# Cross attention with a table per layer for the places of maxima tiles, preparation pieces, evacuations and the turn

**Profile.** One profiled execution on the slowest core, in us unless ns is written; L12 is line 12 of the kernel. 1 busy time (PEld: TensorE's weight loads), 2 busy tenths in 40 slices (PEclk: granted clock), 3 DMA queues, 4 the chain that ended last, 5 costly groups with the idle time before them and its releaser, 6 DMA issues. The chain is left out here.

```text
span 5608.5 us, 168125 instructions
## 1 busy us (share of the span) xinstructions
PE 4687.2 (84%) x72434; PEld 2927.4 (52%) x72434; DVE 3878.7 (69%) x7814; ACT 2923.3 (52%) x4527; POOL 1466.7 (26%) x1189
## 2 busy tenths in 40 slices
PE   4858888889887676999999987888586799999987
PEld 2624555555553453555555553564363355555554
DVE  5547888888874554888888863555554688888883
ACT  2324666666664332666666663215323366666664
POOL 1024444444410103333333310000201333333320
PEclk6668999999998566999999998999766799999998
DMA  3425555555520436666666630540241555666640
GB/s 82 67 65 170 183 156 166 179 159 168 176 89 12 86 50 185 192 188 195 198 199 202 196 99 16 185 154 1 62 72 46 177 184 184 193 189 197 195 130 17
DMA packets 481664, 766.00 MB, mean 137 GB/s; under 512 B 144922, under 2 KB 381882, under 8 KB 468538
## 3 DMA queue, kind: packets, MB, share of 16 engines
q1 hardware_dynamic: 462394, 741.14, 44.5%
q10 hardware_dynamic: 18528, 14.11, 1.1%
HBM read 465.48 MB, written 287.75 MB: 134 GB/s over the span
## 5 line engine op out<-in xcount | busy, mean ns | idle before, releaser
L1295 DVE TENSOR_REDUCE maxima<-ps 100x1 f32<-100x482 f32 (+1 forms) x4608 | 2719.4, 649 | 654.0 <-PE ps L1136 643.2
L1250 ACT ACTIVATE probs<-ps 128x800 f32<-128x800 f32 (+1 forms) x2304 | 1784.9, 834 | 538.8 <-PE ps L1159 536.5
L1136 PE MATMUL ps<-kst,qst 48*100 48x482 bf16 (+1 forms) x4608 | 1256.4, 407 | 147.3 <-DVE maxima L1295 77.0
L1347 POOL TENSOR_TENSOR kparts<-kf,zero 128x512 bf16<-128x512 f32 (+2 forms) x448 | 545.1, 1217 | 1950.9 <-ACT kf L1222 1911.4
L1176 PE MATMUL ps<-probs,vals 128*9 128x100 f32 x36864 | 1039.0, 254 | 6.0 <-ACT probs L1250 1.1
L1176 PEld LDWEIGHTS ps<-probs,vals 128*9 128x9 f32 x36864 | 751.4, 92 | 262.3 <-issue 173.2
L1159 PE MATMUL ps<-qst,kst 51*128 51x100 bf16 x18432 | 698.1, 209 | 48.9 <-ACT probs L1250 24.0
L1136 PEld LDWEIGHTS ps<-kst,qst 48*100 48x100 bf16 x4608 | 402.8, 123 | 607.4 <-DVE maxima L1295 391.6
L1159 PEld LDWEIGHTS ps<-qst,kst 51*128 51x128 bf16 x18432 | 526.9, 97 | 331.3 <-issue 189.1
L1228 ACT ACTIVATE vals<-ps 128x512 f32<-128x512 f32 (+1 forms) x288 | 161.9, 562 | 488.7 <-PE ps L1119 488.7
L1113 PE MATMUL ps<-ctxT,perm_wk_L 128*128 128x512 f32 (+1 forms) x576 | 304.3, 631 | 58.6 <-DVE maxima L1295 32.6
(11 more groups left out here) (260 smaller groups left out, 4521.3 us busy)
## 6 DMA issues: line engine op xcount, KB each, us to landing
kst<-ctx_k_stack SPq DMA_DIRECT2D x96, 2888.0 KB
ctx_k_stack<-kparts SPq DMA_DIRECT2D x192, 541.5 KB
ctx_k_stack<-kparts SPq DMA_DIRECT2D x192, 361.0 KB
ctok<-in_ctx_dram SPq DMA_DIRECT2D x64, 704.0 KB
ctx_k_stack<-kparts SPq DMA_DIRECT2D x192, 180.5 KB
ctx_turned<-ctxT SPq DMA_DIRECT2D x32, 722.0 KB
cT<-ctx_turned SPq DMA_DIRECT2D x32, 722.0 KB, 5.6
ctxT<-ctx_turned SPq DMA_DIRECT2D x32, 722.0 KB
```

Source lines behind the costliest of these rows:

```text
L1136: nc.tensor.matmul(ps[0:N, at:at + w], g.qst[s][row0:row0 + CROWS, j, :], g.kst[s][row0:row0 + CROWS, j, a:a + w], start=True, stop=True). ...
L1250: nc.scalar.activation(probs[kt % 2][hf][0:kts[kt], :].rearrange("p (k n) -> p k n", k=2), src, ACT.Exp).then_inc(exp_done, 1)
L1295: nc.vector.reduce_max(maxima[:, col:col + 1], ps[0:N, at:at + widths[c]], AX.X).then_inc(m_read, 1)
L1347: return nc.gpsimd.tensor_tensor(out, src, g.zero[0:src.shape[0], 0:1].to_broadcast(list(src.shape)), ALU.add)
```

**Starting point.**

| | before |
|---|---|
| median of 3 runs | 5607.03 us (5595.89 to 5628.0) |
| profiled execution | 5610.3 us, its span 5608.5 us |
| granted TensorE clock, mean of the span | 0.881 |
| TensorE matmul busy | 4687.2 us (84%) |
| TensorE weight load busy | 2927.4 us (52%) |
| VectorE busy | 3878.7 us (69%) |
| ScalarE busy | 2923.3 us (52%) |
| GpSimd busy | 1466.7 us (26%) |

**Reference program.**

```python
# layer 0; layers 1 and 3 have the same form without the norm of the context
q_c = _ln(x) @ W_qc + b_qc
kv_c = _ln(context) @ W_kvc + b_kvc
k_c, v_c = jnp.split(kv_c, 2, axis=-1)          # (32, 1444, 128) each, split into 16 heads of 8
c_attn_w = jax.nn.softmax(jnp.einsum('bhqd,bhsd->bhqs', q_c, k_c) * scale, axis=-1)
c_attn_out = jnp.einsum('bhqs,bhsd->bhqd', c_attn_w, v_c)
x = x + c_attn_out.transpose(0, 2, 1, 3).reshape(B, N, H) @ W_cproj + b_cproj
```

**Change tried.** A `Plan` per kind of context replaces the fixed order. `scores[kt]` and `values[kt]` say how many maxima tiles follow the scores and the value matmuls of step kt. `early` and `late` hold pieces that stand ahead of and behind the value matmuls, each as (name, maxima tiles behind it, place of its evacuation on ScalarE): place 0 is between the two exponentials of the step, 1 behind the second, 2 behind the first exponential of the next step. The ring's table is made from the order that results, with two slots of the ring left out at the indices of `skips`. `out` says behind which maxima tile VectorE copies the output. The turn stands in step 7 instead of 8. The number of matmuls, reductions, exponentials and evacuations stays as it was.

```diff
--- before.py
+++ after.py
@@ -961,18 +961,54 @@
         return Batch(self.i, u, self.lag)
-def ring_tables(kt_tiles, skips):
+class Plan:
+    def __init__(self, scores, values, early, late, skips, out):
+        self.scores, self.values, self.early, self.late, self.skips, self.out = scores, values, early, late, skips, out
+    def tiles(self):
+        x, made = 0, []
+        for kt in range(len(self.scores)):
+            for name, n in ([(None, self.scores[kt])] + [p[:2] for p in self.early.get(kt, ())]
+                            + [(None, self.values[kt])] + [p[:2] for p in self.late.get(kt, ())]):
+                made += ([name] if name else []) + list(range(x, x + n))
+                x += n
+        return made
+    def preps(self, kt):
+        return [p for p in self.early.get(kt, ()) + self.late.get(kt, ()) if p[0] != "turn"]
+PLANS = {
+    "normed": Plan((2, 0, 2, 2, 2, 0, 2, 1, 1, 0, 0, 2), (2, 2, 1, 1, 2, 2, 2, 1, 2, 2, 2, 1),
+                   {2: (("V2", 2, 1),), 4: (("K0", 2, 1),), 5: (("K1", 2, 1),)},
+                   {0: (("V0", 2, 1),), 1: (("V1", 1, 1),), 2: (("T0", 1, 1), ("T1", 1, 1), ("T2", 2, 1)),
+                    5: (("K2", 1, 1),), 7: (("turn", 0, 1),)}, (5, 6), 3),
+    "raw": Plan((2, 0, 0, 2, 3, 0, 1, 0, 2, 2, 2, 2), (3, 2, 1, 1, 2, 2, 1, 1, 1, 1, 2, 1),
+                {1: (("V0", 1, 0), ("V1", 2, 1)), 2: (("V2", 2, 0),), 5: (("K1", 2, 0),), 7: (("turn", 0, 2),)},
+                {2: (("T0", 1, 1), ("T1", 2, 1)), 3: (("T2", 1, 1), ("K0", 1, 1)), 6: (("K2", 2, 1),)}, (6, 7), 4),
+    "kept": Plan((2, 1, 1, 0, 2, 0, 3, 0, 2, 2, 2, 2), (2, 2, 3, 2, 3, 2, 2, 1, 1, 1, 2, 1),
+                 {1: (("V1", 2, 1),), 3: (("V2", 2, 0),), 7: (("K2", 0, 1), ("turn", 0, 2))},
+                 {0: (("V0", 2, 1),), 3: (("K0", 2, 1),), 5: (("K1", 1, 1),)}, (0, 1), 3),
+}
+def ring_tables(tiles, skips):
     place, at = {}, 0
     order = []
-    for kt, tiles in enumerate(kt_tiles):
-        for tile in tiles:
-            if tile in skips:
-                at += 1
-            place[tile] = at
-            order.append(tile)
+    for i, tile in enumerate(tiles):
+        if i in skips:
             at += 1
+        place[tile] = at
+        order.append(tile)
+        at += 1
     assert at % 3 == 0
     older = {}
     for tile in order:
@@ -1001,20 +1037,17 @@
     S1 = 6 if kept else 9
     CUTS = [(0, S)] if normed else [(0, BANK), (BANK, 2 * BANK), (2 * BANK, S)]
     ST_BANK, O_BANK, RING = 0, 4 * BANK, 5 * BANK
-    TURN_KT = 8
     K_RUNS = ((0, 3), (3, 2), (5, 1))
     KW = 16 * 2 * len(K_RUNS)
     Q_SLOTS = ((0, 3), (3, 2), (5, 1))
-    if kept:
-        PREPS = {0: ("V0",), 1: ("V1",), 3: ("V2",), 4: ("K0",), 6: ("K1",), 7: ("K2",)}
-        PREP_INDEX = {"K0": 0, "K1": 1, "K2": 2, "V0": 3, "V1": 4, "V2": 5}
-    else:
-        PREPS = {1: ("V0", "V1"), 2: ("V2", "T0"), 3: ("T1", "T2"), 4: ("K0",), 5: ("K1", "K2")}
-        PREP_INDEX = {"T0": 0, "T1": 1, "T2": 2, "K0": 3, "K1": 4, "K2": 5, "V0": 6, "V1": 7, "V2": 8}
-    ring_of = lambda kt: ([4 * kt, 4 * kt + 1, 4 * kt + 2, 4 * kt + 3] + (["turn"] if kt == TURN_KT else [])
-                          + list(PREPS.get(kt, ())))
-    place, older = ring_tables([ring_of(kt) for kt in range(KT)], skips=("turn", 46))
+    plan = PLANS[context]
+    PREP_INDEX = ({"K0": 0, "K1": 1, "K2": 2, "V0": 3, "V1": 4, "V2": 5} if kept else
+                  {"T0": 0, "T1": 1, "T2": 2, "K0": 3, "K1": 4, "K2": 5, "V0": 6, "V1": 7, "V2": 8})
+    tiles = plan.tiles()
+    assert [t for t in tiles if not isinstance(t, str)] == list(range(MT))
+    BEFORE_TURN = len([t for t in tiles[:tiles.index("turn")] if not isinstance(t, str)])
+    place, older = ring_tables(tiles, plan.skips)
     bank_of = lambda tile: RING + BANK * (place[tile] % 3)
     with ExitStack() as st:
@@ -1179,25 +1212,38 @@
                                                skip_group_check=True)
             ins.then_inc(pv_done, 1)
+        def pe_maxima(slot, x, n):
+            for t in range(x, x + n):
+                pe_max(slot, t)
+            return x + n
+        def pe_preps(slot, x, preps):
+            for name, n, place in preps:
+                if name == "turn":
+                    pe_turn_max(slot)
+                else:
+                    pe_prep(slot, name)
+                x = pe_maxima(slot, x, n)
+            return x
         def pe_slot(slot):
             k, before = slot.k(0), slot.k(-1)
+            x = 0
             for kt in range(KT):
                 if k is not None:
                     pe_scores(k, 2 * kt)
                     pe_scores(k, 2 * kt + 1)
-                pe_max(slot, 4 * kt)
-                pe_max(slot, 4 * kt + 1)
+                x = pe_maxima(slot, x, plan.scores[kt])
+                x = pe_preps(slot, x, plan.early.get(kt, ()))
                 if kt == 0 and before is not None:
                     pe_values(before, KT - 1)
                 if kt and k is not None:
                     pe_values(k, kt - 1)
-                pe_max(slot, 4 * kt + 2)
-                pe_max(slot, 4 * kt + 3)
-                if kt == TURN_KT:
-                    pe_turn_max(slot)
-                for name in PREPS.get(kt, ()):
-                    pe_prep(slot, name)
+                x = pe_maxima(slot, x, plan.values[kt])
+                x = pe_preps(slot, x, plan.late.get(kt, ()))
         def act_prep(slot, name):
@@ -1254,9 +1300,17 @@
             for kt in range(KT):
                 if k is not None:
                     act_exp(k, 2 * kt)
+                for name, n, place in plan.preps(kt - 1):
+                    if place == 2:
+                        act_prep(slot, name)
+                for name, n, place in plan.preps(kt):
+                    if place == 0:
+                        act_prep(slot, name)
+                if k is not None:
                     act_exp(k, 2 * kt + 1)
-                for name in PREPS.get(kt, ()):
-                    act_prep(slot, name)
+                for name, n, place in plan.preps(kt):
+                    if place == 1:
+                        act_prep(slot, name)
                 if kt == KT - 2 and normed and k4 is not None:
                     act_ctx_std(k4)
@@ -1327,11 +1381,11 @@
             before, k1, k4 = slot.k(-1), slot.k(1), slot.k(4)
             for x in range(MT):
                 dve_max(slot, x)
-                if x == 2 and before is not None:
+                if x == plan.out and before is not None:
                     dve_out(before)
                 if x == MT - MAX_A - 1 and k1 is not None:
                     dve_rowmax(k1)
-                if x == 4 * TURN_KT + 3 and k1 is not None:
+                if x == BEFORE_TURN - 1 and k1 is not None:
                     dve_negmax(k1)
                 if normed and k4 is not None:
                     if 4 <= x < 4 + KT:
```

**Predicted.** The prediction took TensorE's queue, in short turns with VectorE, to bound the loops. Winning 40% of 290 us TensorE idle time, 115 us, with nothing else moving, gave 5495 us, between 5410 and 5600 us.

**Effect.** About level: a run takes 0.43% less time than it did.

The kernel after takes 5579.5 us (median of 12 runs, 5557.51 to 5587.81) beside 5603.65 us for the kernel before: a ratio of 0.9957 (95% interval 0.9942 to 0.9972), 0.43% faster. The forecast was 5495 us.

The account below looks back on a forecast made before the run.

Parts of the forecast that it names:

- what bounds the loops: In the three loops, TensorE's queue in short turns with VectorE; in layer 0 TensorE is busy 90%, VectorE 85%.
- the new order packs them: In the three loops, maxima tiles moved under preparation pieces give VectorE work there and hold TensorE up less elsewhere.
- 40% were forecast: Share of TensorE's 290 us idle time in the three loops that the change was to win: 115 us.
- Its reading of the plan: Steps of the loops without pieces were to hold 2 or 3 maxima tiles instead of 4, those with pieces 5 to 9.
- The forecast gain of 115 us: Gain over the three loops, 40% of TensorE's 290 us idle time; nothing outside the loops was to move.
- a term for idle time: TensorE's idle time in the three loops, 4.0, 2.5 and 2.6 us a batch, times 32 batches 290 us.
- most of the gain in layer 0: Layer 0's loop was to give most of the 115 us gain.
- shorter steps would meet ScalarE's turn sooner: In the loops, steps made shorter meet ScalarE's own turn sooner; no size of its own was given.
- the share that it did not count on: The part of the loops' 290 us TensorE idle time beyond the 40% taken, with issue gaps and waits for exponentials.
- The rival of the prediction: Each of 24 x 32 evacuations holds TensorE up 0.2 us more: 154 us added, nothing won, 5760 us; slower given 0.10.

**Why the prediction was wrong.**

**The main cause of the outcome.** The change makes the kernel 0.43% faster, 24 us, because layers 1 and 3 gain 26.8 and 21.9 us and layer 0 loses 17.9 us, each read from one trace. (A stage with the same instructions differed by up to 13 us between traces; the loss of layer 0 is borne out by a kernel with the old order put back in layer 0 alone, which took 5557.0 us, 22 us less than the kernel after.) Layer 0 loses although it is packed more densely, because ScalarE's table switch once a batch (root and back, 2.91 us) is no longer covered by TensorE's last steps: TensorE waits 1.57 us at each new batch and then runs at half clock for some 3.4 to 6.8 us. With the square root left out and a function in its place that needs no other table, the kernel after takes 5482.9 us and the kernel before 5587.5 us: the switch costs the new order 97 us and the old one 15 us. Without it the new order would have gained 105 us, 1.9%.

**Right: what bounds the loops, and that the new order packs them.** The prediction said that TensorE and VectorE starve each other in turn, and that moving maxima tiles under the preparation pieces fills TensorE. Its idle time fell from 3.96, 2.45 and 2.57 us a batch to 2.38, 0.89 and 1.72 us in layers 0, 1 and 3: 4.0 us over the three, times 32 batches 128 us, or 44% of the idle time where 40% were forecast. Its reading of the plan was rough: steps without a piece hold 1 to 5 tiles and those with one 1 to 9, not 2 or 3 and 5 to 9.

**Wrong: that idle time won is time won.** The forecast gain of 115 us held only a term for idle time; the clock was put at nothing. TensorE's time at half clock rose by 2.98, 1.08 and 1.19 us a batch, 5.25 us together, times 32 batches 168 us, of which half, 84 us, is lost where TensorE sets the pace. The account closes for the table switch: taking it out of the new order took 1.09 us of idle time and 4.22 us of half clock from a batch of layer 0, which makes 1.09 + 4.22 / 2 = 3.20 us, and the batch became 3.11 us shorter. The Trainium skill's page "TensorE: Matmul & The Clock Gate", section "HAM oscillation", counts the penalty of throttled time as half of it; these runs agree, with 3.20 us by that count beside 3.11 us measured.

Between the kernel before and the kernel after the two terms do not close. They give 1.58 - 2.98 / 2 = 0.09 us a batch won in layer 0, which became 0.36 us longer, and 1.02 us in layer 1, which became 0.79 us shorter; in layer 3 they give 0.25 us beside 0.20 us. The two kernels without the switch show the same remainder in layer 0 at an equal clock: the idle time falls from 3.76 to 1.28 us, 2.48 us, and the batch from 37.77 to 35.71 us, 2.06 us. So some 0.4 us a batch of the idle time won in layer 0 came back as busy time, though the matmuls are the same. A matmul that waits inside a group is counted as busy, which would do it, but no run shows that.

**Wrong: most of the gain in layer 0.** Layer 0 was to give most of the 115 us, and it lost 17.9 us. The prediction saw that shorter steps would meet ScalarE's turn sooner, but held this inside the share that it did not count on. It had not looked for an instruction of ScalarE that is in layer 0 alone. The trace before has it: two table loads of 1.28 us, hidden but for a wait of 0.28 us, because ScalarE had caught up (1.41 us idle ahead of its last full exponentials) and TensorE had four maxima tiles in each of the last two steps. The new order leaves two and three there. Putting four back in both, taken from the steps just ahead, won 19 us against the kernel after, but the wait stayed at 1.03 us: the old order had been covered also by TensorE's own waits for VectorE (0.79 us in the last step of the batch shown), which the new packing removed; its last step lasted 3.6 us, and one of four tiles in the new packing 2.4 us.

The page "ScalarE: Activation LUTs" of the Trainium skill, section "What ACT_TABLE_LOAD costs", gives about 1283 ns for the load, as the trace has it (1.28 us), and 2.66 us for a switch with its drain. The trace shows less here: from the first load to the next exponential 2.91 us with both loads and the root in it.

**The rival of the prediction** for a slower kernel, that each evacuation of a piece holds TensorE up for 0.2 us more, came in part, without any idle time of TensorE that the traces put down to it. Weight loads of maxima tiles now wait for ScalarE's evacuations, in layer 1 most (2300 to 3300 us of the kernel after, where the kernel before has one such wait of 0.3 us):

```profile
PEld ps L1169 <- ACT ctxT L1262: 25.0, 54, 0.8
PEld ps L1169 <- ACT kf L1268: 6.3, 27, 0.2
```

No group of matmuls waited for an evacuation there or in the other layers, and TensorE's idle time fell all the same, in layer 1 to 0.89 us a batch. The waits of these weight loads for VectorE changed little: 38.5 us in 400 us of layer 0, beside 41.8 us before.

**What stays open.** Density alone did not lower the clock in layer 0: without the switch the new order keeps TensorE busy for 97% of a stretch of layer 0 at a clock of 0.99. In layers 1 and 3 the half clock stands at rarer and longer waits, for transfers that the new order reaches earlier: in layer 1 the first scores of a batch wait for the rows of negated maxima, in layer 3 the first maxima tile of a batch (tile 32, now in step 6 and formerly in step 8) for the batch's loads.

```profile
PE ps L1192 <- DMA qst<-nparts: 17.2, 14, 2.5
...
4997.04 0.33 SPq L1460 DMA_DIRECT2D kst<-ctx_k_stack  x1
4997.41 9.20 SPq L1467 DMA_DIRECT2D qst<-cross_q_parts  x12
...
5010.41 0.64 PE L1169 MATMUL ps<-kst,qst 48*100 48x482 bf16 x2 [2.52 <-issue]
```

The first line is from the waits of layer 1, 2300 to 3300 us of the kernel after (17.2 us in 14 waits, beside 2.3 us in 4 before); the others are the loads for one such tile in layer 3 and the wait before it. That tile waits for the stack of keys and for the query rows. The trace has the last piece of the stack landing at 5007.85 us and the last of the query rows, which SyncE issues behind it in 12 transfers over 9.2 us, at 5010.32 us. So it is the query rows that the tile waited for, and all 15 waits above 0.9 us in layer 3 (4500 to 5400 us) ended 0.09 us after theirs. All 10 falls of the clock in layer 3 and all 7 in layer 1 (2300 to 3300 us) stand within 2 us of the end of a wait of 0.9 us or more. No run took these waits away, so their share of the half clock is read from the traces and not shown by experiment.

**What to carry to other kernels.**

When a schedule is packed tighter for two engines, look for what a third one does once a round in the places where the slack is taken out: here 2.91 us of ScalarE, covered before but for 0.28 us, turned a gain of 105 us into one of 24 us. Idle time spread in short pieces can be cheaper than less of it with one long piece: layer 0 of the kernel before without the switch idled 3.76 us a batch in waits of at most 0.8 us and ran 0.94 us at half clock, the kernel after idled 2.38 us with a wait of 1.57 us in it and ran 5.15 us. The lower clock can cost more than the wait (2.1 us beside 1.1 us a batch here). So add a term for the clock to the sum, and compare the matmuls that pass in a stretch, not only the busy share: layer 0 went from 90% to 94% busy and did no more work.

**What the runs showed of the hardware.**

In layer 0 the clock fell in every batch at a wait of 1.57 us (22 times from 640 to 1500 us), and with one of 1.03 us still in most (17 times), and it stood at 0.50 for several microseconds of full work (958 to 965 us in the stretch shown). With the wait taken away it fell 4 times in 24 batches. A busier TensorE, 97% against 94% of 800 to 1400 us, had the higher clock, 0.99 against 0.94. Two table loads with a square root between them kept ScalarE from its exponentials for 2.91 us.
